# Layer 0 attention: unnormalised probabilities, the softmax sums applied to the output, and a plain fp32 output projection

## The diff under test

Probabilities stay unnormalised. ScalarE scales the identity matrix by the reciprocal sums of a unit (`diag0`, 128x128); a matmul of all ones with that diagonal (`spread0`, two of 128x128 per pair, plain fp32) puts the reciprocal of each query's sum on every partition, in the second half of PSUM bank 6; ScalarE copies it to SBUF (`share0`, 128x256), and VectorE multiplies the weighed values by it as it evicts them (`o_out0`), in the place of the split by `o_hi0` and `o_lo0`. The output projection takes plain fp32 `OT` and the raw weights; the split of the output weights on VectorE and GpSimd is gone, and their DMA now waits for the projection that last read the buffer.

```diff
 # TensorE
             def output0(g):
-                pe.wait_ge(L0["wo_lo"], g + 1)
-                pe.wait_ge(L0["o_lo"], PAIRS * g + PAIRS)
+                pe.wait_ge(L0["wo_in"], 16 * g + 16)
+                pe.wait_ge(L0["o_out"], PAIRS * g + PAIRS)
...
-                        last = product(nc, out0[:, t, :], OT[:, g % 2, h, t * P:(t + 1) * P],
-                                       W[:, O0 + h * H:O0 + (h + 1) * H], h == 0, h == 3)
+                        last = nc.tensor.matmul(out0[:, t, :], OT[:, g % 2, h, t * P:(t + 1) * P],
+                                                W_raw[:, O0 + h * H:O0 + (h + 1) * H], start=h == 0, stop=h == 3)
...
             def turn_probs0(g, u):
                 n = g * UNITS + u
-                pe.wait_ge(L0["pnorm"], n + 1)
+                pe.wait_ge(L0["prob"], n + 1)
...
+            def spread0(g, p):
+                n = g * PAIRS + p
+                pe.wait_ge(L0["diag"], g * UNITS + 2 * p + 2)
+                if p == 1 and g >= 1:
+                    pe.wait_ge(L0["x_done"], g)
+                elif n >= 1:
+                    pe.wait_ge(L0["o_out"], n)
+                for t in range(TT):
+                    last = nc.tensor.matmul(bank(6, P, at=T + t * P), ones, diag[:, (2 * p + t) % 4, :], start=True,
+                                            stop=True)
+                last.then_inc(L0["spread"], 1)
+
             def weigh0(g, p):
...
-                if p == 1 and g >= 1:
-                    pe.wait_ge(L0["x_done"], g)
-                elif n >= 1:
-                    pe.wait_ge(L0["o_lo"], n)
+                pe.wait_ge(L0["share"], n + 1)
...
                     if now:
                         score0(*now)
+                    if pair:
+                        spread0(*pair)
 # ScalarE
-            def pnorm0(g, u):
-                p = probs[u % 2][:, 0:key_tiles(u % 2) * P]
-                act.wait_ge(L0["rsum"], g * UNITS + u + 1)
-                nc.scalar.activation(p, p, ACT.Copy, scale=RC[:, u % 4, 0:1]).then_inc(L0["pnorm"], 1)
-
-            def o_hi0(g, p):
-                act.wait_ge(L0["outt"], g * PAIRS + p + 1)
-                nc.scalar.activation(OT.hi[:, g % 2, p, :], bank(6, T), ACT.Copy).then_inc(L0["o_hi"], 1)
+            def share0(g, p):
+
+                n = g * PAIRS + p
+                act.wait_ge(L0["spread"], n + 1)
+                if n >= 1:
+                    act.wait_ge(L0["o_out"], n)
+                nc.scalar.activation(share, bank(6, T, at=T), ACT.Copy).then_inc(L0["share"], 1)
+
+            def diag0(g, u):
+
+                n = g * UNITS + u
+                if n >= 4:
+                    act.wait_ge(L0["spread"], (n - 4) // 2 + 1)
+                act.wait_ge(L0["rsum"], n + 1)
+                nc.scalar.activation(diag[:, u % 4, :], ident[:, :], ACT.Copy, scale=RC[:, u % 4, 0:1])\
+                    .then_inc(L0["diag"], 1)
...
-                    now, last, before, pair = unit_at(g, s), unit_at(g, s - 1), unit_at(g, s - 2), pair_at(g, s - 1)
+                    now, last, before, pair = unit_at(g, s), unit_at(g, s - 1), unit_at(g, s - 2), pair_at(g, s)
                     if pair:
-                        o_hi0(*pair)
+                        share0(*pair)
                     for h, k in events_at(g, s - 1, "P"):
                         raw0(h, k)
-                    if last:
-                        pnorm0(*last)
...
                     if now:
                         exp0(*now)
+                    if last:
+                        diag0(*last)
 # VectorE
-            def o_lo0(g, p):
-                dve.wait_ge(L0["o_hi"], g * PAIRS + p + 1)
-                nc.vector.tensor_tensor(OT.lo[:, g % 2, p, :], bank(6, T), f32(OT.hi[:, g % 2, p, :]), ALU.subtract)\
-                    .then_inc(L0["o_lo"], 1)
+            def o_out0(g, p):
+                dve.wait_ge(L0["share"], g * PAIRS + p + 1)
+                dve.wait_ge(L0["outt"], g * PAIRS + p + 1)
+                nc.vector.tensor_tensor(OT[:, g % 2, p, :], bank(6, T), share, ALU.mult)\
+                    .then_inc(L0["o_out"], 1)
...
-            def wo_hi0(g):
-                dve.wait_ge(L0["wo_in"], 16 * g + 16)
-                nc.vector.tensor_copy(W.hi[:, O0:GW], W_raw[:, O0:GW]).then_inc(L0["wo_hi"], 1)
```

More of the change, by code:

```diff
@@ L74 @@
 FP8_MAGIC = 1.5 * 2.0 ** 20
-ATTN0_SEMS = ("w_in wo_in proj turned scores pt outt y raw squares t_vec prob pnorm pt_hi o_hi w_hi wo_hi sums cosine "
-              "v_hi roped rope_sum norm t_hi rowmax nmax rsum pt_lo o_lo x_done w_lo wo_lo var rstd v_lo t_lo").split()
+ATTN0_SEMS = ("w_in wo_in proj turned scores pt outt y raw squares t_vec prob diag pt_hi w_hi sums cosine "
+              "v_hi roped rope_sum norm t_hi rowmax nmax rsum pt_lo o_out spread share x_done w_lo var rstd v_lo t_lo").split()
 ATTN1_SEMS = ("proj raw sums aggr var rstd norm turned t_vec t_hi t_lo c_hi c_lo wo_hi wo_lo scores nmax prob rsum "
@@ L96 @@
 T_AFTER = (("raw", 2), ("raw", 3), ("raw", 5), ("t_vec", 3), ("t_vec", 4))
-SPLITS, OUT_SPLITS = (2, 4, 5), (3, 7, 7, UNITS)
+SPLITS = (2, 4, 5)
 FIRST_ORDER = (3, 4, 2, 0, 1)
@@ L222, in build @@
         PT = Split(sb("PT_hi", [P, 2, KEY_TILES, T], F32R), sb("PT_lo", [P, 2, KEY_TILES, T], F32R))
-        OT = Split(sb("OT_hi", [P, 2, 4, T], F32R), sb("OT_lo", [P, 2, 4, T], F32R))
+        OT = sb("OT", [P, 2, 4, T])
         V1 = sb("V1", [P, 3, KEY_TILES, P])
@@ L234, in build @@
         XS = sb("XS", [P, XS_END])
+        diag = XS[:, 0:4 * P].rearrange("p (u n) -> p u n", u=4)
+        ones, share = XS[:, 4 * P:5 * P], XS[:, 5 * P:5 * P + T]
         stat = sb("stat", [P, 8, 6])
@@ L271, in build @@
         XG = prob[:, 0:HC * G1 * OWN].rearrange("p (c g n) -> p c g n", c=HC, g=G1)
-        XGs = OT[:, 0, :, :].view("p a n -> p (a n)").view("p (c g n) -> p c g n", c=HC, g=G1)
+        XGs = QT[:, 0, :, :].view("p a n -> p (a n)").view("p (c g n) -> p c g n", c=HC, g=G1)
         weT = TV[0:NE1, 0, 0:OWN]
@@ L277, in build @@
         act_f = KN[0:OWN, 1, 512:512 + 2 * I1].rearrange("p (e n) -> p e n", e=2)
-        act_T = OT[0:IH, 1, 0, :].view("p (e n) -> p e n", e=2)
+        act_T = QT[0:IH, 1, 0, :].view("p (e n) -> p e n", e=2)
         UP1, DN1 = HC * 2 * I1, 2 * H
@@ L307, in build @@
         own_copied, stored = sem("own_copied"), sem("stored")
-        LOADS, N_CONSTS, EARLY_CONSTS = 9, 18, 10
+        LOADS, N_CONSTS, EARLY_CONSTS = 9, 19, 11
         L0 = {n: sem(f"attn0_{n}") for n in ATTN0_SEMS}
@@ L391, in _ @@
                     sp.dma_start(W_raw[:, expert_raw(1):expert_raw(1) + EW], we_d[1]).then_inc(e_in[1], 16)
[L392 to L395, removed]
+                if g >= 2:
+                    sp.wait_ge(L0["y"], g - 1)
+                    sp.dma_start(W_raw[:, O0:GW], wg_d[g - 1, :, O0:GW]).then_inc(L0["wo_in"], 16)
+            sp.wait_ge(L0["y"], GROUPS0 - 1)
+            sp.dma_start(W_raw[:, O0:GW], wg_d[GROUPS0 - 1, :, O0:GW]).then_inc(L0["wo_in"], 16)
+            sp.wait_ge(L0["y"], GROUPS0)
             sp.dma_start(W_raw[:, expert_raw(2):expert_raw(2) + EW], we_d[2]).then_inc(e_in[2], 16)
@@ L501, in output0 @@
             def output0(g):
-                pe.wait_ge(L0["wo_lo"], g + 1)
-                pe.wait_ge(L0["o_lo"], PAIRS * g + PAIRS)
+                pe.wait_ge(L0["wo_in"], 16 * g + 16)
+                pe.wait_ge(L0["o_out"], PAIRS * g + PAIRS)
                 if g + 1 < GROUPS0:
-                    pe.wait_ge(L0["o_lo"], PAIRS * g + PAIRS + 1)
+                    pe.wait_ge(L0["o_out"], PAIRS * g + PAIRS + 1)
                 for t in range(TT):
                     for h in range(4):
-                        last = product(nc, out0[:, t, :], OT[:, g % 2, h, t * P:(t + 1) * P],
-                                       W[:, O0 + h * H:O0 + (h + 1) * H], h == 0, h == 3)
+                        last = nc.tensor.matmul(out0[:, t, :], OT[:, g % 2, h, t * P:(t + 1) * P],
+                                                W_raw[:, O0 + h * H:O0 + (h + 1) * H], start=h == 0, stop=h == 3)
                 last.then_inc(L0["y"], 1)
@@ L514, in last_output0 @@
                 g = GROUPS0 - 1
-                pe.wait_ge(L0["wo_lo"], g + 1)
-                pe.wait_ge(L0["o_lo"], PAIRS * g + heads[-1] + 1)
+                pe.wait_ge(L0["wo_in"], 16 * g + 16)
+                pe.wait_ge(L0["o_out"], PAIRS * g + heads[-1] + 1)
                 pe.wait_ge(L0["pt_lo"], GROUPS0 * UNITS - 1)
@@ L519, in last_output0 @@
                     for t in range(TT):
-                        last = product(nc, bank((7, 0)[t], H), OT[:, g % 2, h, t * P:(t + 1) * P],
-                                       W[:, O0 + h * H:O0 + (h + 1) * H], h == 0, h == PAIRS - 1)
+                        last = nc.tensor.matmul(bank((7, 0)[t], H), OT[:, g % 2, h, t * P:(t + 1) * P],
+                                                W_raw[:, O0 + h * H:O0 + (h + 1) * H], start=h == 0,
+                                                stop=h == PAIRS - 1)
```

(9 more changed lines are left out.)

## What the kernel has to compute

```python
# layer 0 attention; 16 heads in 4 groups (one K/V head each), head 128, 512 context keys + 256 own keys
q = rope(rms_norm(x @ wq));  k_full = concat(rms_norm(ctx @ wk_ctx), rope(rms_norm(x @ wk)));  v_full = concat(ctx @ wv_ctx, x @ wv)
scores = einsum('blhd,bmhd->bhlm', q, k_full) / sqrt(128) + causal_mask
probs = softmax(scores, axis=-1)
out = einsum('bhlm,bmhd->blhd', probs, v_full).reshape(B, L, 2048)
x = x + out @ wo
# then: layer 0 mixture of experts (8 experts, top 2), layer 1 attention in quantised values, layer 1 mixture of experts
```

## Where the time went without the edit

| | |
|---|---|
| measured time, median of 3 | 438.92 us (438.76 to 459.29) |
| span of the profiled execution, slowest core (core 4) | 436.3 us |
| spans of the 8 cores in it | 431.0 to 436.3 us |
| TensorE (PE) busy | 342.6 us, 79% |
| VectorE (DVE) busy | 341.7 us, 78% |
| ScalarE (ACT) busy | 242.4 us, 56% |
| GpSimd (POOL) busy | 206.3 us, 47% |
| DMA moved | 34.51 MB |
| the chain that ended last | DVE 39%, PE 28%, issue 16%, POOL 7%, ACT 4% |
| the pipelined steps of layer 0 attention | about 60 us to 198 us of the span |

### Its profile

One profiled execution on the slowest core, in us unless ns is written; L12 is line 12 of the kernel. 1 busy time (PEld: TensorE's weight loads), 2 busy tenths in 40 slices (PEclk: granted clock), 3 DMA queues, 4 the chain that ended last, 5 costly groups with the idle time before them and its releaser, 6 DMA issues.

```text
span 436.3 us, 6823 instructions; the slowest of 8 cores (431.0 to 436.3 us)
## 1 busy us (share of the span) xinstructions
PE 342.6 (79%) x2290; PEld 302.2 (69%) x2290; DVE 341.7 (78%) x816; ACT 242.4 (56%) x459; POOL 206.3 (47%) x231
## 2 busy tenths in 40 slices
PE   0749777996999998972999993898889888663597
PEld 0626676886988887961999992677778777552375
DVE  2799897787698777647689988999999999814763
ACT  1423656864686778653475424666667766422353
POOL 3496676375364420025044323466676766713124
PEclk9956698996999999997899996889999999855579
DMA  7802012000030001020516261312443231304300
GB/s 204 282 6 68 32 49 62 35 2 0 2 143 4 2 9 40 2 96 0 194 56 234 59 236 28 96 48 99 146 146 140 63 113 59 115 0 172 116 0 6
DMA packets 8866, 34.51 MB, mean 79 GB/s; under 512 B 1472, under 2 KB 2048, under 8 KB 7424
## 3 DMA queue, kind: packets, MB, share of 16 engines
q1 hardware_dynamic: 8832, 34.08, 23.3%
HBM read 33.95 MB, written 0.07 MB: 78 GB/s over the span
## 4 chain that ended last, share of the span: by engine, by line
DVE 39%; PE 28%; issue 16%; POOL 7%; ACT 4%; DMA 3%; SPq 2%; DVEq 0%; POOLq 0%; ACTq 0%
PE PS L184 7%; PE PS L185 7%; PE PS L186 7%; DVE KN L1545 4%; PE PS L546 3%; DVE stat L1527 2%; POOL rr L1824 2%; DVE PT_lo L1296 2%; DVE KN L1273 2%; DVE MX L1372 2%; DVE W_lo L1427 2%; DMA W_raw<-in_w_groups 2%; DVE V L1188 2%; DVE QT_hi L1495 1%; DMA mu<-in_mask_up 1%
## 5 line engine op out<-in xcount | busy, mean ns | idle before, releaser
L1824 POOL TENSOR_TENSOR rr<-vv,vec 128x2 f32<-128x2 f32 (+1 forms) x44 | 36.5, 830 | 3.5
L904 ACT ACTIVATE prob<-PS,NM,RQ 128x640 f32<-128x640 f32 (+1 forms) x32 | 29.9, 935 | 11.1 <-DVE NM L1375 11.0
L1899 POOL TENSOR_TENSOR W_lo<-W_raw,W_hi 128x1024 fp32r<-128x1024 f32 x8 | 20.7, 2591 | 32.5 <-ACT W_hi L954 32.5
L1545 DVE TENSOR_SCALAR KN<-KN,mv,rr 128x128 f32<-128x128 f32 (+1 forms) x64 | 33.7, 574 | 2.4 <-POOL rr L1824 2.3
L890 ACT ACTIVATE prob<-prob,RC 128x640 f32<-128x640 f32 (+1 forms) x32 | 28.2, 881 | 13.0 <-DVE RC L1291 12.9
L1296 DVE TENSOR_TENSOR PT_lo<-PS,PT_hi 128x640 fp32r<-128x640 f32 (+1 forms) x32 | 28.4, 886 | 7.0 <-ACT PT_hi L884 6.9
L1372 DVE TENSOR_REDUCE MX<-PS 128x1 f32<-128x640 f32 (+1 forms) x32 | 28.2, 882 | 5.7 <-PE PS L537 5.6
L184 PE MATMUL PS<-KT_hi,QT_hi 128*128 128x512 f32 x80 | 29.8, 373 | 3.6 <-DVE QT_lo L1250 3.0
L546 PE MATMUL PS<-ident,prob 128*128 128x128 f32 x176 | 25.7, 283 | 7.0 <-DVE PT_lo L1296 7.0
L184 PE MATMUL PS<-PT_hi,V_hi 128*128 128x256 f32 x96 | 29.9, 312 | 1.4 <-DVE PT_lo L1296 1.3
L184 PE MATMUL PS<-W_hi,ctx_hi 128*128 128x256 f32 x96 | 29.4, 306 | 1.2 <-DVE ctx_lo L1328 1.1
(11 more groups left out here) (273 smaller groups left out, 1284.8 us busy)
## 6 DMA issues: line engine op xcount, KB each, us to landing
W_raw<-in_w_experts SPq DMA_DIRECT2D x8, 1024.0 KB, 5.1
W_raw<-in_w_groups SPq DMA_DIRECT2D x14, 512.0 KB, 6.5
W_raw<-in_w_groups SPq DMA_DIRECT2D x8, 768.0 KB, 5.7
W_raw<-in_w_groups SPq DMA_DIRECT2D x3, 1024.0 KB, 6.2
W_raw<-in_w_experts SPq DMA_DIRECT2D x5, 608.0 KB, 5.6
W_raw<-in_w_groups SPq DMA_DIRECT2D x8, 256.0 KB, 5.7
XS<-in_w_experts SPq DMA_DIRECT2D x2, 608.0 KB, 4.2
V<-in_w_experts SPq DMA_DIRECT2D x1, 608.0 KB, 5.3
```

The lines of the kernel that those rows point to most:

```text
L904: nc.scalar.activation(probs[t][:, 0:w], PS[:, base:base + w], ACT.Exp, bias=NM[:, u % 4, 0:1], scale=RQ[:, col:col + 1], accum_out=SM[:, ...
L1545: last = nc.vector.tensor_scalar(kn[:, m, :], raw[:, m, :], mv[0:rows_, n % 2, m, 0:1], rr[0:rows_, n % 2, m:m + 1], ALU.subtract, ALU.mult)
L1824: nc.gpsimd.tensor_tensor(root, vv[0:rows_, n % 2, 0:blocks], minus_half[0:rows_, :].broadcast_to([rows_, blocks]), ALU.pow).then_inc(L["r ...
```

## Expected

The prediction took TensorE as nearly full, busy 113.7 of 130 us, so little more than its 16.3 us idle could be won. From 438.9 us, 6 us for shorter waits and 1 us at the attention's end gave 432 us, range 425 to 439.

## On the chip

Run time went up by 0.51%.

| | before | after |
|---|---|---|
| measured time, median of 20 runs each | 438.65 us | 440.55 us |
| ratio | | 1.0051, 95% interval 1.0034 to 1.0069 |
| span of the profiled execution, slowest core | 436.3 us | 437.2 us (core 5) |
| GpSimd busy | 206.3 us | 196.0 us |
| end of layer 0 attention (start of the last additions to X), median of the 8 cores | 196.2 us | 197.8 us |

No change at the 2% level, and slower by half a per cent, where 432 us were forecast. The ratio and its interval are of fast runs alone, without those in which one die ran at a lower clock, and 0.51% of 438.65 us is 2.2 us, where the two medians of all runs lie 1.9 us apart. In the last row 1.5 us are there when the attention ends.

A forecast was written before the change was run, and what follows sets the result against it.

The forecast's parts named there:

- TensorE's own work hardly changes: Layer 0 attention on TensorE: output projections save 3.7 us over four groups, spreading matmuls add 3.9 us, sum about 0.
- I expect that to give back those 7 us: Transposes' idle time waiting for PT_lo behind the normalisation: 7 us won back, less 1 us of new stops, so -6 us.
- "rest" of the idle time: TensorE's idle time other than the PT_lo waits: it waits on VectorE's norms and rotary work and stays.
- At the end of the attention ... -1 us: Eviction one step instead of 0.38 + 0.42 us, last projection half 1.0 us instead of 1.4: -1 us.
- The rival: Spread, share copy, then weigh costs 0.8 us more for 16 pairs: about 451 us; slower by over 2% given 0.07.

## Afterwards

### Why the prediction was wrong

**The main cause.** The change was forecast to bring 7 us and brought a loss of about 2 us (440.55 against 438.65 us, ratio 1.0051). Spreading the reciprocal sums costs 4.6 us: with the diagonal, the spreading matmuls and the copy of the shares left out, the kernel took 436.02 us, ratio 0.9947 against 1.0051. The two other parts of the change bring 0.9 and 1.4 us, and cannot pay for it. The change fails because what it takes away was waiting time of ScalarE, and what it puts in lies on TensorE and on the last steps of the pipeline, which set the end.

**"TensorE's own work hardly changes": wrong, the step on sizes.** It was worked out from 15 records of 128 columns in 1.84 us, taken for 15 matmuls of 0.12 us. But a plain fp32 matmul leaves two records: 128 where the layer 1 projection's program issues 64, and 64 for the 32 spreading matmuls. One costs 0.24 us at 128 columns and 0.48 us at 256. So the output projections went up, from 24 x 0.12 = 2.9 us to 8 x 0.48 = 3.8 us a group, instead of down to 2.0, and the spreading is 32 x 0.24 = 7.7 us instead of 3.9. The sum was 3.8 + 7.7 = 11.5 us of added work, not zero.

**"I expect that to give back those 7 us", the transposes' waits for PT_lo: wrong, and the largest miss.** With the scaling of the probabilities left out of the kernel before, and nothing put in, it took 437.04 us against 438.13 us of the kernel before beside it, ratio 0.9979: 0.9 us. TensorE was busy 113.8 us of the same 130, as before, and its transposes still waited 6.9 us for PT_lo. The 12.9 us that the scaling had waited for its reciprocals, and its own 28.2 us, were ScalarE's time. ScalarE's work did fall about as forecast, by 14.7 us (242.4 to 227.7) where over 16 were expected; it brought nothing more. The waits that TensorE does have stand in the few steps that VectorE stretches to 9.5 us and more with rotary products, ahead of the maxima; there the exponential waits 3.7 us for VectorE, and a shorter chain behind the exponential changes nothing. The prediction saw this for the "rest" of the idle time. It held for the PT_lo waits too, since the stretched VectorE stream makes PT_lo late. What was won is three times 0.5 us by the traces, twice in the first group, where the pipeline fills, and once in the third.

**What was not forecast at all: the projection in plain fp32 is a gain.** Alone it took 436.50 us, ratio 0.9967, 1.4 us faster with 3.8 us more on TensorE. It drops the split of the output weights, and in group 0 that split stood in VectorE's stream for 1.02 us and, on GpSimd, held two rotary products up by 1.9 us: the step from the fourth to the fifth unit went from 9.9 to 6.9 us. The later splits cost little, and the longer projections give back about half of it, 0.6 us in each of three steps (4.7 to 5.3 us in the last group).

**"At the end of the attention ... -1 us": wrong in sign.** From the last row maxima to the end the changed kernel takes 13.9 us, before 12.6. The eviction did become one step of 0.42 us. But the last projection half takes 2.0 us, not 1.0, and the last two weighings start 0.7 and 0.9 us after PT_lo is there, because they wait for their share.

**The rival, the round trip from TensorE to ScalarE and back ahead of each weighing: right in mechanism, too large in size.** It was priced at 0.8 us for each of 16 pairs, 12.8 us. With the last two spreadings and one share copy put ahead, and the same work, the kernel took 437.94 us, ratio 1.0008 against 1.0051: 1.9 us, give or take 1.3, from two pairs alone. The traces show 1.1 us of it, from the last row maxima to the end (13.9 us to 12.8). In the pipelined steps ScalarE waits for the spreading (13.4 us between 60 and 190 us), but the copy is ready behind the transposes and TensorE stands for a share once in that stretch, 1.5 us, at the last weighing but one.

**TensorE's work has no fixed price.** Twice the spreading matmuls gave 443.49 us, 3.2 us for 7.7 us of work; a single fp32r matmul a pair gave 438.19 us, 1.6 us back for 5.8. The steps show where it is paid. Twice the spreading adds 0.44 us, nearly its 0.48, in seven of the steps between units, and 0.1 us or nothing in nearly all others; the single fp32r matmul takes off 0.3 us in five of those seven and 0.1 in two. Against the kernel without spreading, the changed kernel is 0.5 to 0.7 us longer in these five steps, 3.4 us in all up to the last unit, and 1.5 us longer from there to the end. These 4.9 us leave out three steps in which the cores of one run differ, and stand against the measured 4.6. With the fp32r matmul the same two figures are 1.5 and 1.2 us, 2.7 against the measured 2.9: what stays is mostly the wait for the share at the end. Why three of the five steps are longer by 0.7 us, more than the spreading's own 0.48, was not tested.

### What to carry to other kernels

Before taking an operation off an engine, look what that engine waits for next: if the following step waits for a different engine, the time only turns into another wait, as ScalarE's did (PT_hi waited 7.8 us for the transposes before, 23.0 after). Count records against the matmuls that the program issues before taking a duration per matmul from a trace. In the drain of a pipeline, put a small copy that the next large operation wants ahead of everything in that engine's order that nobody is waiting for. And compare two executions step by step, not by positions: one step that depends on the granted clock moved everything behind it on some cores by 1.5 us and more. Parts of a change added up well here: -0.21% without the scaling and -0.33% with the plain fp32 projection alone, -0.53% together.

### What the runs showed of the hardware

- A plain fp32 matmul leaves two records and takes 0.48 us for 256 columns at the full clock, four times the 0.12 us of an fp32r one; the fp32 transposes leave one record each (176 for 16 x 11) and take 0.11 us for 128 columns (0.66 us for 6).
- A VectorE product of two SBUF operands, 128x128, took 2.48 us while GpSimd ran a 2.45 us subtraction, and 1.37 us when GpSimd's operation beside it took 1.34 us: in all four pairs looked at, it ends 0.14 to 0.15 us after GpSimd's does.
- After the same 2.7 us of standing, TensorE's granted clock stayed at 1.00 on cores 2 and 3 of the changed kernel and fell to 0.50, 1.2 of 2.4 GHz, on the six others. On core 4 fp32r matmuls of 256 columns then started 0.21 us apart instead of 0.12. The same step took 4.5 us on every core that kept the full clock and 5.9 to 7.1 us on every core where it fell, in the kernel before, the changed one and those without spreading and with the last two spreadings ahead.
